# Seven extra fp32 transposes of the identity in the second part of every TensorE step

**Profiler page.** One profiled execution on the slowest core, in us unless ns is written; L12 is line 12 of the kernel. 1 busy time (PEld: TensorE's weight loads), 2 busy tenths in 40 slices (PEclk: granted clock), 3 DMA queues, 4 the chain that ended last, 5 costly groups with the idle time before them and its releaser, 6 DMA issues.

```text
span 733.7 us, 10638 instructions
## 1 busy us (share of the span) xinstructions
PE 600.3 (82%) x3494; PEld 349.3 (48%) x3529; DVE 601.2 (82%) x1144; ACT 623.4 (85%) x507; POOL 116.6 (16%) x94
## 2 busy tenths in 40 slices
PE   4747648888889889897978888888897979869997
PEld 2423125363536454555545454535363636456574
DVE  7889997989897979788898989897989798975152
ACT  2448798999999898989799999999999999995441
POOL 4034033203020211112111111120202020311000
PEclk9975557898989897869799897989798979899999
DMA  4027240302121210203030303030303020200000
GB/s 118 0 40 162 86 104 12 81 13 59 23 66 23 51 37 24 61 15 71 14 71 14 71 14 71 14 71 14 71 14 71 0 58 1 58 1 1 1 29 29
DMA packets 15866, 31.87 MB, mean 43 GB/s; under 512 B 2656, under 2 KB 8160, under 8 KB 13792
## 3 DMA queue, kind: packets, MB, share of 16 engines
q0 software_dynamic: 2304, 16.78, 11.3%
q1 hardware_dynamic: 12496, 14.18, 7.2%
q10 hardware_dynamic: 1040, 0.58, 0.4%
HBM read 9.50 MB, written 4.19 MB: 19 GB/s over the span
## 4 chain that ended last, share of the span: by engine, by line
PE 41%; ACT 23%; issue 18%; DVE 13%; another core or an unknown queue 2%; DMA 1%; SPq 1%; DVEq 0%; ACTq 0%
PE PS L1018 14%; ACT X L502 9%; PE PS L1026 6%; DVE Z L751 6%; ACT Z L503 5%; PE PS L1042 5%; PE PS L1001 5%; ACT PT L512 4%; DVE Z L765 2%; PE PS L1053 2%; ACT Z L492 2%; PE PS L1084 2%; PE PS L1004 2%; PE PS L1095 1%
## 5 line engine op out<-in xcount | busy, mean ns | idle before, releaser
L751 DVE TENSOR_SCALAR_CACHE_REDUCE Z<-PS 128x512 f32<-128x512 f32 (+3 forms) x384 | 193.2, 554 | 45.4 <-PE PS L1004 22.7
L1018 PE MATMUL PS<-ident,Z 128*128 128x128 f32 x1152 | 190.9, 292 | 37.9 <-ACT PT L512 36.0
L512 ACT ACTIVATE PT<-PS 128x512 f32<-128x512 f32 x288 | 163.0, 602 | 36.0 <-PE PS L1026 20.7
L1018 PEld LDWEIGHTS PS<-ident,Z 128*128 128x128 f32 x1152 | 148.6, 152 | 63.9 <-ACT PT L512 41.0
L765 DVE TENSOR_TENSOR Z<-Z 128x4616 f32<-128x4616 f32 x32 | 160.2, 5007 | 1.1 <-ACT Z L492 1.1
L1001 PE MATMUL PS<-Ks,Qs 64*128 64x512 bf16 (+3 forms) x384 | 133.4, 386 | 30.6 <-DVE Z L751 20.4
L761 DVE TENSOR_TENSOR Z<-Z,X 128x2568 f32<-128x2568 f32 (+1 forms) x32 | 145.2, 4541 | 8.1 <-ACT Z L503 8.1
L1042 PE MATMUL PS<-PT,Vg 128*18 128x512 f32 (+7 forms) x768 | 122.9, 666 | 30.7 <-DVE yS L772 30.7
L492 ACT ACTIVATE Z<-Z 128x4616 f32<-128x4616 f32 x32 | 129.7, 4057 | 0.0
L502 ACT ACTIVATE X<-Z 128x4616 f32<-128x4616 f32 (+1 forms) x32 | 127.1, 3973 | 2.8 <-DVE Z L755 2.6
L503 ACT ACTIVATE Z<-Z 128x4616 f32<-128x4616 f32 (+1 forms) x32 | 126.9, 3965 | 0.0
(11 more groups left out here) (146 smaller groups left out, 365.2 us busy)
## 6 DMA issues: line engine op xcount, KB each, us to landing
Z<-X POOLq DMA_DIRECT2D x16, 1024.0 KB, 7.2
Qs<-qk_parts SPq DMA_DIRECT2D x56, 48.0 KB
Ks<-qk_parts SPq DMA_DIRECT2D x56, 48.0 KB
qk_parts<-Z SPq DMA_DIRECT2D x6, 256.0 KB, 3.7
qk_parts<-PT SPq DMA_DIRECT2D x6, 256.0 KB, 3.3
xres<-in_L_attn_x SPq DMA_DIRECT2D x4, 256.0 KB, 5.9
out<-X SPq DMA_DIRECT2D x4, 256.0 KB, 2.3
Qs<-qk_parts SPq DMA_DIRECT2D x28, 32.0 KB
```

The source lines that it names most:

```text
L512: nc.scalar.activation(PT[:, u % 2, k, :], PS[:, T0 + k % NTB, :], ACT.Exp, scale=-SIGMA).then_inc(p_ready, 1)
L751: nc.vector.tensor_scalar(Z[:, u, own:own + w], PS[:, Z0 + i % NZB, 0:w], ONE_EPS, None, ALU.max, ALU.min, accum_out=Z[:, u, col:col + 1]) ...
L1018: mm(PS[:, bank, o:o + P], Z[:, u, OFF[t] + jt * P:OFF[t] + (jt + 1) * P], ident[:], is_transpose=True, start=(o == 0), stop=True, skip_gr ...
```

**Starting point.**

- median of 3 runs: 732.27 us
- profiled execution: 736.12 us
- its span in the profile: 733.7 us
- mean granted TensorE clock: 0.858
- ScalarE busy: 623.4 us (85%)
- VectorE busy: 601.2 us (82%)
- TensorE matmul busy: 600.3 us (82%)
- fp32 transposes of `Z` (L1018): 190.9 us in 1152
- TensorE idle, waiting for a clamp (L1001 <- L751): 20.4 us in 43
- ScalarE idle, waiting for bins (L512 <- L1026): 20.7 us in 24

**Reference program.**

```python
x = x + attn(layernorm(x)); x = x + ffn(layernorm(x))
# attn, for each of the 2 x 16 heads:
neg_inner = tq @ tk.T - sq @ sk.T              # 1024 x 1024, causal
dist = arccosh(maximum(neg_inner, 1.0 + 1e-07))
attn = softmax(where(causal, -dist ** 2 / sqrt(D), -inf)) * spike_mask
y = attn @ v
```

**Modification.** After the pieces 1, 2, 3, 4, 8, 10 and 11 of the second part of a step, TensorE transposes the fp32 identity once more, into columns 384 to 511 of the PSUM bank whose first 288 columns hold the sums. Nothing reads these columns. In halves with `h` = 1 the first of the seven waits until the normalisation of the group before is done. The first step of the kernel is left out, so 15 steps have them.

```diff
--- before.py
+++ after.py
@@ -99,6 +99,8 @@
 
 EXPS = 6
 BIN_AFTER = (5, 7, 9)
+IDLE_AT = 3 * P
+WARM_B = (1, 2, 3, 4, 8, 10, 11)
 EPS_LN = 1e-5
 ONE_EPS = float(np.float32(1.0 + 1e-7))
 MASKED = 1e35
@@ -1053,6 +1055,14 @@
                     last = mm(yt[:, :, i, :], yS[:, u % 2, i * P:(i + 1) * P], sel[:], start=True, stop=True)
                 last.then_inc(y_summed, 1)
 
+
+            def keep_warm(n, bank=S0, normalised=None):
+
+                if normalised is not None:
+                    pe.wait_ge(y_norm, normalised + 1)
+                for i in range(n):
+                    mm(PS[:, bank, IDLE_AT:IDLE_AT + P], ident[:], ident[:], is_transpose=True, start=True, stop=True,
+                       skip_group_check=True)
 
             def y_transposes(b):
                 pe.wait_ge(y_norm, QUADS * (b + 1) + 1)
@@ -1143,6 +1153,8 @@
                         scores(*after(g, h)[0], i)
                     if not begin and i in BIN_AFTER:
                         transposed(*prev(g, h)[1], BIN_AFTER.index(i))
+                    if not begin and i in WARM_B:
+                        keep_warm(1, normalised=g if h and i == WARM_B[0] else None)
                 if not begin:
                     for k in range(len(BIN_AFTER), NB):
                         transposed(*prev(g, h)[1], k)
```

**Predicted.** It took the engines to share the bound, ScalarE and VectorE close to full and TensorE adding waits where its clock is low. Sum: 732.3 - 8.5 (falls gone) + 1.5 (later score pieces) = 725.3 us, between 718.5 and 734.

**After the run.** Change in run time: +2.6%.

The changed kernel takes 752.46 us (median of 4 runs, 747.09 to 757.11) against 731.62 us: 1.0258 times as long, 95% interval 1.0202 to 1.0314. The range of the prediction ended at 734.

A forecast was written before the change was run, and what follows sets the result against it.

The forecast's parts named there:

- the added work fills the gaps ahead of the fall, so I expect most falls in this stage to go: Stage of scores and first bins: transposes fill TensorE's waits for VectorE, so most clock falls there go; the following stage's stays.
- the term of -8.5 us: Gain from clock falls that go in the stage of scores and first bins; falls were put at perhaps 9 us in the median run.
- costs little: New TensorE wait for the normalisation: claimed cheap, since the first clamp stands behind the normalisation on VectorE anyhow.
- the 1.5 us that I gave to all delays together: Later score pieces remaining on the path: 0.1 us a half by estimate, 1.5 us in all.
- The rival forecast: Clock falls as often; transposes delay scores and bins, 15 x 0.77 = 11.6 us, making 743.9; slower by over 1% had chance 0.12.

**Why the prediction was wrong.**

**The main cause.** The added TensorE work, with its wait for the normalisation, in the halves that hold the normalisation (`h` = 1) costs most of the time. With the transposes in these halves alone the kernel took 747.2 us (ratio 1.0179, about two thirds of the change's 1.0258); in the other halves alone, 732.4 us (0.9993). In the traces six `h` = 1 halves of the loop grew from 226.9 to 247.2 us. The falls to 1.2 GHz that begin in their stages of scores and first bins last 48 us together, against 24 before, and such a stage has more to do at that clock. All six now fall, against four before; with the transposes in these halves alone it was again four, but 44 us, so it is longer falls more than more of them. Of the 20.3 us some 10 are the transposes' own time, an estimate from halves with like falls, times six: 1.8 us with a short fall (38.99 us against 37.21), 1.7 with a long one (40.91 against 39.18, the latter from the kernel with transposes in the other halves alone). The other 10 are what is left for the longer stay at the low clock. The six `h` = 0 halves took 4.4 us less.

**The step that failed** is "the added work fills the gaps ahead of the fall, so I expect most falls in this stage to go", which gave the term of -8.5 us. It treated all halves as alike. In the halves with the normalisation all six fell, for twice as long, and what stands in the place of that gain is a loss of some 10 us. Nor does more work there act in proportion: none in these halves gave 732.4 us, three 744.0, fourteen 736.2. In the `h` = 0 halves none of six stages fell, where before one of six fell and another fall stood just behind; but that is no success of the step. With the transposes in the `h` = 1 halves alone the `h` = 0 stages did not fall either, though nothing had been added to them, and with the transposes in the `h` = 0 halves alone the kernel was no faster than before.

**The wait.** I said that the new wait "costs little", since the first clamp stands behind the normalisation anyway. Put in alone it made the kernel 0.76% slower (interval 0.28 to 1.24%), 5.6 us by the ratio, more than the 1.5 us that I gave to all delays together. Where the clock stayed up in the stage, an `h` = 1 half with the transposes took 37.4 us with the 0.95 us gap that the wait makes, and 37.1 us with two of them moved to where there is no gap. But the wait is not the main cause. My first explanation after seeing the traces was that the gap behind two pieces brings the clock down each time. With the gap and the transposes in the `h` = 1 halves alone two of six of these stages kept the clock, and with the gap taken away two runs of four still took 747 and 749 us. With the wait alone, in the longest of its runs (743.9 us), the `h` = 1 halves took no longer than before, and the extra time stood in three `h` = 0 halves of 41 us.

**The price of the transposes.** The prediction put 0.1 us a half on the path, 1.5 us in all. With no fall in the stage a half with seven took 0.5 to 0.8 us more than 36.6 us if `h` = 1 (37.1 us without the gap, 37.4 with it), and nothing more if `h` = 0, where the time is hidden. In a fallen stage TensorE is the engine that all others wait for, and there the same seven cost 1.7 to 1.8 us. The rival forecast was that the clock falls just as often and that all 15 halves pay the 0.77 us which seven take at full clock: 743.9 us. It had the direction right, but its price is a mean that no kind of half pays: near nothing in half of them, about twice as much in the fallen ones. And it left out that falls would become longer; the kernel came to 752.5.

**Whether a transpose counts as work for the clock** was tried as a rival of its own. The Trainium skill (TensorE: Matmul & The Clock Gate, Part 4) says that transposes do not count as busy for the clock gate the way matmuls do; by that, plain matmuls in their places should have held the clock up. With two plain bf16 matmuls for each transpose the kernel took 750.2 us (ratio 1.0243), about as slow as the change (752.5, ratio 1.0258), and four of six `h` = 1 stages still fell, for 41 us together. So here the measurement does not bear it out as the cause.

**What stays open.** What decides which halves fall, and for how long, was not isolated. What TensorE did just ahead does not decide it alone: in the kernel with transposes in the `h` = 1 halves alone, five stages began alike (TensorE busy 3.05 or 3.06 of the 4 us around the first clamp, at full clock), and three of them fell and two did not. The traces show patterns that repeat: with seven, two halves took 78.56 us twice running, with a fall each time; with fourteen, 75.1 us twice running without one in the stage. And one program takes several times: the change itself ran 747.1, 748.7, 756.3 and 757.1 us. The Trainium skill (the same page, Part 1) says that the gate samples activity in periods that run free of the kernel, so that its phase at the start varies from run to run; that fits these spreads, but no run here set the phase. Also open is the third of the loss that neither kind of half shows alone. Part of it may lie behind the last of the twelve halves, where the span gained 5.4 us (0.6 to 5.3 in the traces of the experiments) and the granted clock was 0.91 against 0.95.

**What to carry to other kernels.**

Work added to hold TensorE's clock up is real work wherever the clock falls all the same, and there TensorE is the engine that the others wait for: price it at the low clock (here 1.7 to 1.8 us for what takes 0.77), stage by stage, and expect only hidden stages to get it free. In a loop like this one, whose clock falls in some passes and not in others, a small shift in one half can come with falls in another, so test such a change by halves (in one kind of stage, then the other) and by amount, and do not expect the time to follow the amount. A wait that comes with the filler is part of the change and needs its own run. And when falls are gone from a stage, look whether they are also gone where nothing was added.

**What the runs showed of the hardware that was not expected.**

- The busy share just ahead does not tell by itself whether the clock of a stage falls: with seven transposes in the `h` = 1 halves alone TensorE was busy 3.05 or 3.06 of 4 us at the start of five stages, each time at 1.00; two kept the clock, three went to 0.50.
- The stage of scores and first bins takes 7.4 to 8.2 us from first clamp to last at full clock with seven or fourteen added, and 11.3 to 12.3 us in the deepest falls, with about 14 us at half clock from close behind the stage's first clamp on.
- Two plain bf16 matmuls of 128 columns and one fp32 transpose of 128, in the same places, gave nearly the same time: 750.2 against 752.5 us, with falls in four and in six of six `h` = 1 stages.
